# Remainder rows loaded and split earlier, and start-up transfers issued from two queues

## The edit

The helpers of the loads and copies take the engine that issues them. ScalarE's queue issues the second half of the first store, half of the tiles of `near` for chunk 0, and half of the first copies of x1. SyncE loads the remainder rows of chunks 2 and 3 ahead of its half of these copies. In step 0 ScalarE makes their high part ahead of its cast of `pnear` (it was after the cast of `pfar`), and GpSimd their low part ahead of the product of chunk 2 (it was behind it).

```diff
--- before.py
+++ after.py
@@ -221,6 +221,28 @@
         def begun(at):
             return at is None or at > 0
 
+
+        def store_copy(eng, f0, pair, s):
+            dst = bass.AP(emb, f0 * ROW + pair * (2 * N), [[ROW, F], [PAIR_GATHERS * D, GS], [1, PAIR_GATHERS * D]])
+            eng.dma_start(dst, gathered[s][:, :, :]).then_inc(emb_stored, 16)
+
+        def load_h0(eng, col, s2, s3):
+            eng.dma_start(h0[s2][:, :], bass.AP(emb, col, [[ROW, F], [0, SH], [1, N]])).then_inc(near_in[s3], 16)
+
+        def load_near_tiles(eng, col, s3, ks):
+            for k in ks:
+                src = bass.AP(emb, SH * k * ROW + col, [[ROW, F], [ROW, SH], [1, N]])
+                eng.dma_start(near[s3][:, k, :], src).then_inc(near_in[s3], 16)
+
+        def load_near(eng, col, s2, s3):
+            load_h0(eng, col, s2, s3)
+            load_near_tiles(eng, col, s3, range(K1))
+
+        def replicate_x1(eng, halves):
+            for h in halves:
+                src = x1[F * h:F * (h + 1), :].unsqueeze(1).to_broadcast([F, SH, N])
+                eng.dma_start(x1rep[:, h, :], src).then_inc(x1rep_in, 16)
+
         block = ctx.enter_context(nc.Block())
 
         @block.gpsimd
@@ -254,8 +276,17 @@
                 for g in range(PAIR_GATHERS):
                     gather(g, pair)
 
+            def remainder_low(pair):
+                pool.wait_ge(rem_hi_ready, pair + 1)
+                nc.gpsimd.tensor_tensor(rem_parts[2 * REM:3 * REM, :], rem_prod[:, :],
+                                        rem_parts[0:REM, :].bitcast(fp32), ALU.subtract).then_inc(rem_lo_ready, 1)
+
             def step(c, turn, u, at):
                 pair, odd = turn * (U // 2) + u // 2, u % 2
+                if at == 0:
+                    pool.wait_ge(rem_prod_ready, 2)
+                    remainder_low(1)
+                    pool.wait_ge(rem_lo_ready, 2)
                 if within(at, 2):
 
                     pool.wait_ge(acc1_ready, c + 2)
@@ -265,15 +296,15 @@
                                             ).then_inc(p1_ready, 1)
                 if odd and within(at, 3):
                     remainder_products(pair + 2)
-                if not odd and within(at, 2):
-                    pool.wait_ge(rem_hi_ready, pair + 2)
+                if not odd and begun(at) and within(at, 2):
 
                     pool.wait_ge(p1_ready, c + 3)
-                    nc.gpsimd.tensor_tensor(rem_parts[2 * REM:3 * REM, :], rem_prod[:, :],
-                                            rem_parts[0:REM, :].bitcast(fp32), ALU.subtract).then_inc(rem_lo_ready, 1)
+                    remainder_low(pair + 1)
                     pool.wait_ge(rem_lo_ready, pair + 2)
                 if within(at, 7 - odd):
                     if not odd:
+                        if at == 0:
+                            pool.wait_ge(p1_ready, 3)
 
                         pool.wait_ge(emb_stored, STORES * pair + STORES)
                         place_idx(pair + 3, u // 2)
@@ -294,50 +325,42 @@
             sp.dma_start(bias2[:, :], a["L0_rec_b2"].rearrange("(p one) -> p one", one=1)).then_inc(small_in, 16)
             sp.dma_start(dense_n[:, :, :], a["dense_ctx"].rearrange("(t p) c -> p t c", p=P)).then_inc(small_in, 16)
 
-            def load_near(col, s2, s3):
-                sp.dma_start(h0[s2][:, :], bass.AP(emb, col, [[ROW, F], [0, SH], [1, N]])).then_inc(near_in[s3], 16)
-                for k in range(K1):
-                    src = bass.AP(emb, SH * k * ROW + col, [[ROW, F], [ROW, SH], [1, N]])
-                    sp.dma_start(near[s3][:, k, :], src).then_inc(near_in[s3], 16)
-
             def load_far(col, s):
                 for k in range(K2):
                     src = bass.AP(emb, SH * (K1 + k) * ROW + col, [[ROW, F], [ROW, SH], [1, N]])
                     sp.dma_start(far[s][:, k, :], src).then_inc(far_in[s], 16)
 
             def load_rem(col):
+
                 for t, f0 in ((rem_a, 0), (rem_b, HALF)):
                     src = bass.AP(emb, f0 * ROW + col, [[ROW, HALF], [N, 2], [1, N]])
                     sp.dma_start(t[:, :], src).then_inc(rem_in, 16)
-
-            def replicate_x1():
-                for h in range(A2):
-                    src = x1[F * h:F * (h + 1), :].unsqueeze(1).to_broadcast([F, SH, N])
-                    sp.dma_start(x1rep[:, h, :], src).then_inc(x1rep_in, 16)
 
             def store_rows(pair, s, fills):
                 sp.wait_ge(rows_gathered[s], GATHERS * fills)
                 sp.sem_inc(stores_begun, 1)
                 for f0 in (0, F):
-                    dst = bass.AP(emb, f0 * ROW + pair * (2 * N), [[ROW, F], [PAIR_GATHERS * D, GS], [1, PAIR_GATHERS * D]])
-                    sp.dma_start(dst, gathered[s][:, :, :]).then_inc(emb_stored, 16)
-
-            store_rows(0, 0, 1)
+                    store_copy(sp, f0, pair, s)
+
+
+            sp.wait_ge(rows_gathered[0], GATHERS)
+            store_copy(sp, 0, 0, 0)
             sp.wait_ge(emb_stored, STORES)
-            load_near(0, 0, 0)
+            load_h0(sp, 0, 0, 0)
+            load_near_tiles(sp, 0, 0, range(0, K1 // 2))
             load_rem(0)
-            load_near(N, 1, 1)
+            load_near(sp, N, 1, 1)
             store_rows(1, 1, 1)
             load_far(0, 0)
+            sp.wait_ge(emb_stored, 2 * STORES)
+            sp.wait_ge(rem_prod_ready, 1)
+            load_rem(2 * N)
             sp.wait_ge(x1_ready, 1)
-            replicate_x1()
-            sp.wait_ge(emb_stored, 2 * STORES)
+            replicate_x1(sp, [0])
 
             sp.wait_ge(tp_copied, 2)
             sp.wait_ge(p1_ready, 1)
-            load_near(2 * N, 0, 2)
-            sp.wait_ge(rem_prod_ready, 1)
-            load_rem(2 * N)
+            load_near(sp, 2 * N, 0, 2)
             sp.wait_ge(w2_wide, 1)
             sp.wait_ge(w2_second, 1)
             load_far(N, 1)
@@ -360,7 +383,7 @@
                     sp.wait_ge(x1_ready, c + 2)
                     sp.sem_inc(copies_begun, 1)
                     sp.wait_ge(x1p_ready, c + 1)
-                    replicate_x1()
+                    replicate_x1(sp, range(A2))
                 if odd and within(at, 3):
 
                     sp.wait_ge(emb_stored, STORES * pair + 3 * STORES)
@@ -370,7 +393,7 @@
 
                     sp.wait_ge(pnear_ready, c + 1)
                     sp.wait_ge(p1_ready, c + 2)
-                    load_near((c + 3) * N, 1 - odd, u % 3)
+                    load_near(sp, (c + 3) * N, 1 - odd, u % 3)
                 if within(at, 2):
                     sp.wait_ge(pfar_ready, c + 1)
                     load_far((c + 2) * N, odd)
@@ -680,21 +703,27 @@
             act.wait_ge(w2_in, 16)
             nc.scalar.copy(w2wide.rearrange("o (h m) -> o h m", m=2 * F)[:, :, F:2 * F],
                            w2n.rearrange("o (h m) -> o h m", m=F)).then_inc(w2_second, 1)
+
+            def high_weights(h):
+                act.wait_ge(tp_filled, 6 + h)
+                nc.scalar.copy(flat(w2hi[:, K1 * h:K1 * (h + 1), :]), tp[1 - h % 2][:, :]).then_inc(part_hi, 1)
+
+            act.wait_ge(rows_gathered[0], GATHERS)
+            store_copy(nc.scalar, F, 0, 0)
+            act.wait_ge(emb_stored, STORES)
+            load_near_tiles(nc.scalar, 0, 0, range(K1 // 2, K1))
             act.wait_ge(w2_second, 1)
             act.wait_ge(w2_wide, 1)
             for h in range(A2):
                 last = nc.scalar.copy(in_tiles(w2staged[:, A2 + h, :]), diagonals(w2wide, 0, F * h))
             last.then_inc(near_staged, 1)
-
-            def high_weights(h):
-                act.wait_ge(tp_filled, 6 + h)
-                nc.scalar.copy(flat(w2hi[:, K1 * h:K1 * (h + 1), :]), tp[1 - h % 2][:, :]).then_inc(part_hi, 1)
-
             high_weights(0)
             remainder_hi(0)
             act.wait_ge(small_in, 16 * SMALL_DMAS)
             act.wait_ge(acc1_ready, 1)
             hidden1(0)
+            act.wait_ge(x1_ready, 1)
+            replicate_x1(nc.scalar, [1])
             for h in range(1, T_SPLIT // K1):
                 high_weights(h)
             direct1(0, 0)
@@ -718,7 +747,7 @@
 
                     act.wait_ge(x1rep_in, 16 * A2 * c + 16 * A2)
                     hidden1(1 - odd)
-                if not odd and at != 0 and within(at, 2):
+                if not odd and within(at, 2):
                     remainder_hi(pair + 1)
                 act.wait_ge(pnear_ready, c + 1)
                 if begun(at):
@@ -735,8 +764,6 @@
                 if begun(at):
                     act.wait_ge(acc2_ready, c)
                 nc.scalar.copy(phi[:, T_NEAR:T_SPLIT, :], pfar[:, 0, :, :]).then_inc(hi_far_ready, 1)
-                if at == 0:
-                    remainder_hi(1)
                 if at == CHUNKS - 1:
                     for n in TOP_ORDER[0:M1]:
                         top_relu(n)
```

## The program it belongs to

```python
e = stack([tbl_f[ids[:, f]] for f in range(32)], axis=1)       # 1024 x 32 x 64
def _cin_layer(h, h0, W, b):
    Wr = W.reshape(W.shape[0], h.shape[1], h0.shape[1])
    x = jnp.einsum('bhd,bmd,ohm->bod', h, h0, Wr) + b[None, :, None]
    return jax.nn.relu(x)
x1 = _cin_layer(e, e, W1, b1)                                  # 128 x 1024 weights
direct2 = _cin_layer(x1[:, :64], e, W2, b2)                    # 128 x 2048 weights
z = sum(concatenate([x1[:, 64:], direct2], axis=1), axis=-1)
h = concatenate([z, dense_ctx], axis=1)
h = maximum(h @ W_top1 + b_top1, 0); h = maximum(h @ W_top2 + b_top2, 0)
y = h @ W_top3
```

## Where the time went without the edit

| what | us |
|---|---|
| time before, median of 3 runs (2048.46 to 2048.8) | 2048.58 |
| the profiled execution's own time | 2048.25 |
| its span | 2046.3 |
| TensorE matmuls busy | 2016.5 (99%) |
| VectorE busy | 1979.8 (97%) |
| ScalarE busy | 1635.1 (80%) |
| GpSimd busy | 1524.9 (75%) |
| L472, products `pnear` and `pfar`, mean of one | 4.412 and 4.421 |
| L477, low parts `plo` of `pnear` and of `pfar`, mean of one | 4.443 and 2.292 |
| L263, GpSimd's product `prod`, mean of one | 4.582 |
| granted TensorE clock, 48.40 to 52.90 us | 0.80 |
| granted TensorE clock, 52.90 to 59.10 us | 0.59 |
| granted TensorE clock, the stretches read ahead of and behind these two | 1.00 |

### Its profile

One profiled execution on the slowest core, in us unless ns is written; L12 is line 12 of the kernel. 1 busy time (PEld: TensorE's weight loads), 2 busy tenths in 40 slices (PEclk: granted clock), 3 DMA queues, 4 the chain that ended last, 5 costly groups with the idle time before them and its releaser, 6 DMA issues.

```text
span 2046.3 us, 28743 instructions
## 1 busy us (share of the span) xinstructions
PE 2016.5 (99%) x6910; PEld 1299.9 (64%) x6910; DVE 1979.8 (97%) x543; ACT 1635.1 (80%) x4758; POOL 1524.9 (75%) x580
## 2 busy tenths in 40 slices
PE   5999999999999999999999999999999999999999
PEld 2666666666666666666666666666666666666664
DVE  6999999999999999999999999999999999999992
ACT  4688888888888888888888888888888888888883
POOL 4778778778778778778778778778778778778520
PEclk9999999999999999999999999999999999999999
DMA  7677777767777777777777777776777777777740
GB/s 237 183 218 202 210 205 201 211 204 196 215 205 200 210 206 200 210 207 195 215 207 199 208 209 199 212 206 193 217 207 198 209 209 198 210 208 199 209 118 0
DMA packets 239330, 406.50 MB, mean 199 GB/s; under 512 B 33377, under 2 KB 50273, under 8 KB 239090
## 3 DMA queue, kind: packets, MB, share of 16 engines
q1 hardware_dynamic: 231026, 397.10, 67.0%
q0 software_dynamic: 8192, 8.40, 2.0%
HBM read 321.49 MB, written 16.78 MB: 165 GB/s over the span
## 4 chain that ended last, share of the span: by engine, by line
DVE 60%; issue 35%; PE 3%; DVEq 0%; DMA 0%; ACT 0%; POOL 0%; SPq 0%; ACTq 0%; POOLq 0%
DVE pnear L472 27%; DVE pfar L472 16%; DVE plo L477 16%; PE acc L544 0%; PE x1p L633 0%; PE acc L567 0%; PE acc L633 0%; PE acc L540 0%; PE acc L556 0%; PE acc L557 0%; DMA x1rep<-x 0%; POOL gathered L242 0%; PE x1p L515 0%; PE acc L640 0%; ACT phi L726 0%
## 5 line engine op out<-in xcount | busy, mean ns | idle before, releaser
L242 POOL DMA_INDIRECT gathered<-in_tables,idx x256 | 766.2, 2993 | 104.8 <-issue 53.0
L263 POOL TENSOR_TENSOR prod<-near,h 128x2048 f32<-128x2048 f32 x126 | 577.3, 4582 | 177.0 <-PE acc L547 175.0
L726 ACT CAST phi<-pnear 128x4096 fp32r<-128x4096 f32 x128 | 465.8, 3639 | 265.6 <-DVE pnear L472 265.6
L556 PE MATMUL acc<-phi,w2lo 128*128 128x512 f32 x1536 | 601.5, 392 | 1.3 <-ACT phi L726 1.3
L557 PE MATMUL acc<-phi,w2hi 128*128 128x512 f32 x1536 | 601.1, 391 | 0.0
L659 ACT ACTIVATE acc<-acc,bias 128x64 f32<-128x64 f32 (+1 forms) x2048 | 576.3, 284 | 8.1 <-PE acc L557 4.9
L472 DVE TENSOR_TENSOR pfar<-far,x1p 128x4096 f32<-128x4096 f32 x128 | 565.9, 4421 | 11.5 <-PE acc L567 3.6
L477 DVE TENSOR_TENSOR plo<-pnear,phi 128x4096 fp32r<-128x4096 f32 x128 | 568.7, 4443 | 0.0
L472 DVE TENSOR_TENSOR pnear<-near,x1p 128x4096 f32<-128x4096 f32 x128 | 564.7, 4412 | 3.5 <-ACT x1p L703 3.5
L544 PE MATMUL acc<-prod,w1T 128*128 128x512 f32 x1024 | 462.7, 595 | 6.0 <-issue 4.5
L567 PE MATMUL acc<-pfar,w2T 128*128 128x512 f32 x1024 | 460.3, 592 | 0.0
(11 more groups left out here) (70 smaller groups left out, 542.5 us busy)
## 6 DMA issues: line engine op xcount, KB each, us to landing
near<-emb_rows SPq DMA_DIRECT2D x512, 256.0 KB
far<-emb_rows SPq DMA_DIRECT2D x512, 256.0 KB, 4.1
x1rep<-x SPq DMA_DIRECT2D x256, 256.0 KB, 4.3
h<-emb_rows SPq DMA_DIRECT2D x128, 256.0 KB
emb_rows<-gathered SPq DMA_DIRECT2D x128, 128.0 KB, 3.5
gathered<-in_tables,idx POOLq DMA_INDIRECT x256, 5.0
rem_a<-emb_rows SPq DMA_DIRECT2D x64, 64.0 KB
rem_b<-emb_rows SPq DMA_DIRECT2D x64, 64.0 KB
```

What stands on the lines that cost most here:

```text
L242: nc.gpsimd.indirect_dma_start(out=gathered[s][:, g, :], out_offset=None, in_=a["tables"], in_offset=bass.IndirectOffsetOnAxis(ap=idx[s][: ...
L263: nc.gpsimd.tensor_tensor(prod1[:, :, :], near[(u + 2) % 3][:, :, :], h0[odd][:, :].unsqueeze(1).to_broadcast([P, K1, N]), ALU.mult).then_ ...
L556: nc.tensor.matmul(acc2[s][:, :], w2lo[:, t, :], phi[:, t, :], start=(t == 0), stop=False)
L726: nc.scalar.copy(phi[:, 0:T_NEAR, :], pnear[:, :, :, :].rearrange("p a k n -> p (a k) n")).then_inc(hi_near_ready, 1)
```

## On the chip

Run time stayed within half a per cent, down by 0.36%.

The change takes the median from 2048.69 us (2048.31 to 2049.12, 6 runs) to 2041.47 us (2040.65 to 2042.33, 6 runs): 7.2 us less. The ratio is 0.9964, with a 95% interval of 0.9952 to 0.9977. The profiled execution was the slowest of the six, 2042.33 us, with a span of 2040.4 us against 2046.3; so the two traces differ by 5.9 us and not by 7.2, and a part of what follows is about that difference.

The account below looks back on a forecast made before the run. The prediction took VectorE and TensorE together to bound the repeating part, so the end moves with VectorE's unbroken start. Its terms, 0.6 + 1.8 + 1.1 + 3.6 = 7.1 us off 2048.6, gave 2041.5 us, range 2040.3 to 2044.2.

Parts of the forecast that it names:

- VectorE's first low part: VectorE's low part of 6.61 us against a mean of 4.44, held by GpSimd's product: 1.8 of the 2.2 us come back.
- GpSimd's product begin at about 40 us: GpSimd's 4.60 us product, held by late remainder rows, begins at about 40 instead of 42.79 us once they come early.
- the second low part: VectorE's next low part, 3.35 against 2.29 us under GpSimd's remainder part: 1.1 us, gone once that part runs ahead.
- VectorE's wait of 3.6 us: VectorE's 3.61 us wait for TensorE, which stands 4.45 us for GpSimd's remainder part: closes with the remainder ready ahead, 3.6 us.
- its first term: At VectorE's first product, waiting 3.53 us for x1's copies: issues halved over two queues start it about 0.6 us earlier.
- the split first store and load: At start-up, the shorter first store and split first load bring nothing more: TensorE's filler and weight transposes set x1.
- the other three terms: VectorE's two low parts and its wait for TensorE: gains of 1.8, 1.1 and 3.6 us.

## Afterwards

### Why the prediction was right, and where it was not

- It forecast 2041.5 us in a range of 2040.3 to 2044.2 us, from 2048.6; the medians are 2041.47 and 2048.69 us. The main cause is as it said, the remainder rows of chunks 2 and 3, which came late. GpSimd's product waited behind them and lay across VectorE's first low part, and GpSimd's low part of the remainder, late for that and for its high part, kept TensorE standing 4.45 us in step 0. With that part of the change alone, and every transfer back on one queue, the kernel took 2042.08 us. With the transfers split over two queues alone it took 2046.67 us, with an interval that reaches no change.
- It said that VectorE's first low part (the subtraction that makes `plo` from `pnear`), 6.61 us, would get back 1.8 of 2.2 us. It got back 2.19 us (4.42 us), since GpSimd's product ended at 45.85 us, ahead of the low part's start at 46.20. That this product's end is what the low part waited for shows in five kernels: where a GpSimd product or subtraction is still running when it is due, it ends 4.28 to 4.29 us behind that instruction's end (51.67 behind 47.39 us before; 50.97 behind 46.68 with the queues split alone; 51.63 behind 47.34 before with filler matmuls; 49.89 behind 45.61 with GpSimd's low part of the remainder put back behind the product; 50.82 behind 46.54 with the remainder part alone). The prediction had 4.44 us for this distance, which is 0.16 us too long.
- For this step it had GpSimd's product begin at about 40 us. In the profiled execution it began at 41.28 us, and the last thing that it waited for was no longer the remainder rows but the `near` rows of its own chunk. It still ended clear of the low part because VectorE's first product, and with it the low part, began 1.13 us later. So this step held with 0.35 us to spare, for a reason that the prediction did not have; with every transfer on one queue the two overlapped by 0.24 us.
- It said that the second low part would lose its 1.1 us once GpSimd's low part of the remainder ran ahead of it; it went from 3.35 to 2.29 us, and with that part put back late it took 3.35 us again.
- It said that TensorE would go straight on and VectorE's wait of 3.6 us would close. Both did: the eight matmuls of layer 1 took 3.60 instead of 6.18 us and no wait is left. In the kernel before, ten filler matmuls in the stop, with nothing else changed, gave 2045.62 us, 3.0 us less, and a wait of 1.16 us. So some 2.5 us of this term are the low clock behind the stop and the rest is the stop. By the Trainium skill, page "TensorE: Matmul & The Clock Gate", Part 1, the array's default is the 1.2 GHz level, which activity releases. The trace agrees: the granted clock reads 0.50, that is 1.2 GHz, from 51.60 to 55.20 us before, and 1.00 there after.
- The step that failed is its first term, "the product starts about 0.6 us earlier" by halving the issues of x1's copies over two queues. In the profiled execution after, the first product starts 1.13 us later (37.53 against 36.40 us). Of this 0.47 us is x1, layer 1's result for chunk 0, which ScalarE starts to write at 29.91 instead of 29.44 us. The change need not have caused it: the kernel before with filler matmuls in step 0, the same up to there, has x1 at 29.99 us. Four filler matmuls that the kernel runs ahead of this layer 1 took 1.88 to 2.96 us in the eight profiles, layer 1 follows them without a stop in all eight, and x1 started at 29.10 to 30.43 us; so TensorE set x1, as the prediction had it, and the split first store and load gave nothing there. The other 0.66 us are the copies, from first issue to use 5.87 instead of 5.20 us. They took 5.06 to 5.44 us in the four kernels where one queue issued them and 5.64 to 6.20 us in the four where two did: the second issue's 0.6 us was saved, and the transfers took longer. The DMA engines' share is 0.88 and 0.91 from 30 to 36 us before and after, and SyncE's next loads followed the first issue after 0.73 us instead of 1.35. That the copies were slowed by sharing busy engines with these loads fits both, but no run shows it by itself. By the Trainium skill, page "DMA: Bandwidth & Descriptors", section "Issuing engines are not separate DMA queues", two issuers still share the same 16 DMA engines, and only issue time is saved; the runs agree, and show that here even that did not reach the end.
- Most of the missing 0.6 us was made good by terms that were sized low. From the first product on the kernel gained 7.0 us (2009.9 to 2002.9 us, the span less that product's start), where the other three terms sum to 6.5; the first low part is 0.4 of this, 2.19 us and not 1.8. In the two profiled executions the later first product takes 1.1 us of it back (spans 2046.3 and 2040.4 us, 5.9 apart), while the medians lie 7.2 us apart, and the six executions after spread over 1.7 us. So that the median came out within 0.1 us of the forecast is in part luck. Whether the second queue brings the last half microsecond of the median (2041.47 against 2042.08 us without it) is open: the intervals overlap.
- Adding the terms as if each were its own hid how they hang together. With the queues split and the rows loaded early but high and low part of the remainder late, the kernel took 2044.57 us, and 4.5 of the 7.0 us were there: freeing the first low part also let GpSimd finish 1.36 us earlier, cut TensorE's stop to 2.26 us, and left its clock up. The change's order of GpSimd's low part ahead of its product was worth nothing measured (2041.71 us without it).

### What to carry to other kernels

In the start-up of a pipeline, follow a stop of the bottleneck back through every engine: here a small load issued late held a product on a third engine, which held the bottleneck by a conflict of instructions and TensorE by a semaphore. Once a pipeline has no idle time left, what is saved before its first full step stays saved to the end (here 5.82 us at the second `pfar`, 5.85 us near the end). A stop of TensorE can cost more than its own length: behind the stop of 4.45 us eight matmuls took 2.6 us longer, behind one of 2.26 us they took hardly longer (3.67 against 3.60 us). With the DMA engines some nine tenths busy, issuing from a second queue shortened the issue here and not the arrival.

### What the runs showed of the hardware

- VectorE's low parts (two SBUF inputs) and GpSimd's products, subtractions and copies did not share here: whichever came second was held until the other had ended. VectorE's waited for GpSimd's product (6.61 against 4.42 us), and GpSimd's copy of 128x4 numbers, 0.19 us elsewhere, took 4.26 us under a low part. VectorE's products, whose second input is in PSUM, ran beside GpSimd's product at full length (4.41 beside 4.60 us). The Trainium skill, page "GPSIMD Engine Reference", section "1. Specifications", has VectorE instructions with two SBUF inputs contend with GpSimd for SBUF; the traces agree and put a size to it.
- TensorE's granted clock held at 1.00 through a stop of 2.26 us (the remainder's rows early, its high and low part late) and fell to 0.50 with stops of 3.31 us (the queues split alone) and 4.45 us (before).
- Ahead of x1, four filler matmuls took from 1.88 to 2.96 us between runs while the granted clock read 1.00. In the slowest, weight loads stood 0.85 us apart (24.57 and 25.42 us), where before they stood 0.43 us apart (24.23 and 24.66 us); what slowed them is open.
